# First attention: three score banks, one bank of value sums, projections five batches ahead

**Profiler page.** The page is one execution under the profiler, slowest core; times in us unless marked ns, Lnnn a source line. Parts: engine busy times, 40 slices in busy tenths (PEclk is TensorE's granted clock), DMA queues, the critical chain, the costliest instruction groups (busy, mean ns, idle before and its releaser), DMA issues. The chain is left out here.

```text
span 1126.5 us, 22030 instructions
## 1 busy us (share of the span) xinstructions
PE 801.7 (71%) x6146; PEld 541.8 (48%) x6147; DVE 779.0 (69%) x2011; ACT 559.5 (50%) x1472; POOL 509.1 (45%) x590
## 2 busy tenths in 40 slices
PE   2588888888772866601668888857239999999930
PEld 1223333332271655400335555536128999999930
DVE  7888878886357222228768888834987888888748
ACT  2046666667522433314268888842125566565612
POOL 5624434440013777733314445312144666667634
PEclk9569999999955999955779999965559999999975
DMA  7846665662061333341000000003912222222339
GB/s 236 182 100 125 135 133 125 127 132 40 2 229 32 95 102 102 103 144 62 7 15 15 22 14 14 0 1 118 431 73 68 89 91 90 88 84 93 84 105 305
DMA packets 107017, 113.06 MB, mean 100 GB/s; under 512 B 10705, under 2 KB 97633, under 8 KB 106209
## 3 DMA queue, kind: packets, MB, share of 16 engines
q1 hardware_dynamic: 91056, 76.46, 24.6%
q0 software_dynamic: 12288, 33.57, 9.8%
q10 hardware_dynamic: 3616, 2.36, 0.9%
HBM read 76.12 MB, written 36.24 MB: 100 GB/s over the span
## 5 line engine op out<-in xcount | busy, mean ns | idle before, releaser
L547 DVE TENSOR_REDUCE a_nm<-a_psA 128x2 f32<-128x512 f32 x256 | 167.9, 687 | 39.8 <-PE a_psA L645 37.1
L491 ACT ACTIVATE a_E<-a_psB 128x512 f32<-128x512 f32 x256 | 145.9, 597 | 89.4 <-PE a_psB L680 66.2
L1868 PE MATMUL L_t_psG<-L_t_xT,L_t_wtile 128*128 128x128 f32 x1280 | 159.2, 278 | 2.0 <-ACT L_t_xT L1696 1.9
L1868 PEld LDWEIGHTS L_t_psG<-L_t_xT,L_t_wtile 128*128 128x128 f32 x1280 | 153.6, 193 | 14.0 <-issue 9.9
L1666 POOL DMA_INDIRECT L_results<-L_t_y,L_target x128 | 127.5, 996 | 72.0 <-DVE L_t_y L1823 53.2
L1660 POOL DMA_INDIRECT L_t_x<-L_normed,L_source x128 | 124.4, 972 | 58.5 <-PE L_t_psX L1856 31.1
L680 PE MATMUL a_psB<-a_qstk,a_kstk 60*128 60x256 bf16 x512 | 97.2, 282 | 29.9 <-DMA a_kstk<-a_stack 11.3
L899 POOL TENSOR_TENSOR a_kexp<-a_kT,a_headmask 128x1024 f32<-128x1024 f32 x32 | 60.0, 1897 | 110.6 <-DVE a_kT L1073 84.9
L645 PE MATMUL a_psA<-a_kstk,a_qstk 60*128 60x256 bf16 x512 | 105.3, 300 | 5.9 <-DVE a_nm L547 3.3
L965 ACT ACTIVATE a_E<-a_S,a_nmax 128x128 f32<-128x128 f32 x256 | 98.8, 389 | 2.4 <-DVE a_rden L1102 2.4
L1723 ACT ACTIVATE L_t_wtile<-L_wup 128x1024 f32 x80 | 83.5, 1046 | 23.0 <-issue 13.9
(11 more groups left out here) (243 smaller groups left out, 1693.8 us busy)
## 6 DMA issues: line engine op xcount, KB each, us to landing
L_c_rows<-L_results SPq DMA_DIRECT2D x24, 512.0 KB, 4.7
a_stack<-a_hi SPq DMA_DIRECT2D x32, 192.0 KB, 2.4
a_qstk<-a_stack SPq DMA_DIRECT2D x32, 192.0 KB
a_kstk<-a_stack SPq DMA_DIRECT2D x32, 192.0 KB
a_stack<-a_mid SPq DMA_DIRECT2D x32, 128.0 KB, 2.1
L_normed<-L_r_xn SPq DMA_DIRECT2D x2, 2048.0 KB, 8.3
L_wdown<-in_L_down SPq DMA_DIRECT2D x1, 4096.0 KB, 35.0
L_wup<-in_L_up SPq DMA_DIRECT2D x1, 3072.0 KB, 15.9
```

Source lines behind the costliest of these rows:

```text
L491: nc.scalar.activation(E[:, c % 8], psB[c % 2][:], ACT.Exp, scale=SCALE0).then_inc(b_exp, 1)
L547: nc.vector.tensor_reduce(nm[:, v, tt, 4 * k + e:4 * k + e + 3:2], psA[c % 2][:], AX.X, ALU.max, negate=True).then_inc(a_max, 1)
L1868: last = nc.tensor.matmul(psG[b.u][:, f * P:f * P + P], wtile[:, b.u % 2, k, f * P:f * P + P], xT[:, b.u % 2, k, :], start=(k == 0), stop= ...
```

**Starting point.**

| what | us |
|---|---|
| time, median of 3 runs | 1131.38 (1130.9 to 1132.33) |
| the profiled execution: time | 1128.2 |
| the profiled execution: span | 1126.5 |
| TensorE busy over the span | 801.7 (71%) |
| VectorE busy | 779.0 (69%) |
| ScalarE busy | 559.5 (50%) |
| GpSimd busy | 509.1 (45%) |
| first-pass maxima (VectorE, 256 of 687 ns) | 167.9 |
| exponentials (ScalarE, 256 of 597 ns) | 145.9 |
| second-pass scores (TensorE, 512) | 97.2 |
| first-pass scores (TensorE, 512) | 105.3 |
| weighing of values (TensorE, 1024) | 84.3 |

**Reference program.**

```python
q = jnp.einsum('oc,bct->bot', Wq, target) + bq[None, :, None]
k = jnp.einsum('oc,bcs->bos', Wk, source) + bk[None, :, None]
v = jnp.einsum('oc,bcs->bos', Wv, source) + bv[None, :, None]
# 16 heads of 8, 256 targets, 256 sources
dot = jnp.einsum('bhdt,bhds->bhts', q, k) / math.sqrt(HEAD_DIM)
mask = target_mask[:, :, :, None] * source_mask[:, :, None, :]
dot = mask * dot - (1.0 - mask) * NEG
amap = jax.nn.softmax(dot, axis=-1) * mask
out = jnp.einsum('bhts,bhds->bhdt', amap, v)
x = x + jnp.tanh(g_xattn[0]) * out
```

**Modification.** The two banks of value sums become one (psND), and the freed bank is a third one of first-pass scores. Chunk c of batch j uses bank (16 j + c) mod 3, and TensorE waits for the maxima of three chunks before. The transposes of the raw sums and those back go to the bank of the projections (psQK, now also called turned). The first weighing of a batch waits until the sums of the batch before have been copied out. Queries and keys are projected, biased and split five batches ahead, late in the step (after chunk 13 instead of 9); values stay four ahead, after chunk 14 instead of 13. The loops over batches are written out in this stage on all engines.

```diff
--- before.py
+++ after.py
@@ -28,6 +28,7 @@
 MAXROWS, MASKROWS = 3, 9
 HALF = 64
 U = 4
+SCORE_BANKS = 3
 
 NE = 16
 X_LOADS = 4
@@ -68,15 +69,10 @@
         body(Batch(NB // U - 1, u))
 
 
-def all_batches_first_apart(engine, body):
-
-    for u in range(U):
-        body(Batch(0, u))
-    with engine.Fori(1, NB // U - 1) as t:
-        for u in range(U):
-            body(Batch(t, u))
-    for u in range(U):
-        body(Batch(NB // U - 1, u))
+def batch_by_batch(body):
+
+    for j in range(NB):
+        body(Batch(j // U, j % U))
 
 
 class Memory:
@@ -244,13 +240,14 @@
         rden, gden = m.sb("rden", [P, 2, H0]), m.sb("gden", [P, 2, H0])
         outT = m.sb("outT", [P, 2, P])
 
-        psA = [m.psum(f"psA{i}", [P, 2, D]) for i in range(2)]
+        psA = [m.psum(f"psA{i}", [P, 2, D]) for i in range(SCORE_BANKS)]
         psB = [m.psum(f"psB{i}", [P, 2, D]) for i in range(2)]
         psQK = m.psum("psQK", [P, 2, D])
         psV = m.psum("psV", [P, 512])
         psV2 = psV[:, 0:2 * P].rearrange("p (a b) -> p a b", a=2)
         psN = psV[:, P * 2:P * 3].bitcast(BF16).rearrange("p (a b) -> p a b", a=2)
-        psND = [m.psum(f"psND{i}", [P, 2, D]) for i in range(2)]
+        psND = m.psum("psND", [P, 2, D])
+        turned = psQK
 
         s_stats, s_mv, s_veps, s_rstd, s_xn, s_const = m.sems("stats mv veps rstd xn const")
         weights_loaded, first_mask_spread, mask_spread = m.sems("weights_loaded first_mask_spread mask_spread")
@@ -273,7 +270,11 @@
         block = ctx.enter_context(nc.Block())
 
 
-        AV_FREE, EXP_FREE, ADD_FREE, MAX_FREE = 16, 2, 2, 2
+        AV_FREE, EXP_FREE, MAX_FREE = 16, 2, 2
+
+        def score_bank(b, c):
+
+            return psA[(16 * b.j + c) % SCORE_BANKS]
 
 
 
@@ -363,7 +364,7 @@
                 if not b.ahead(4).known_past(NB):
                     move_stacks(b.ahead(4))
 
-            all_batches(sp, step)
+            batch_by_batch(step)
             sp.wait_ge(keep.weights_loaded, 128)
 
         @block.gpsimd
@@ -432,15 +433,17 @@
             split_max(Batch(0, 1))
 
             def step(b):
-                n2, n4 = b.ahead(2), b.ahead(4)
-                if not n4.known_past(NB):
+                n2, n4, n5 = b.ahead(2), b.ahead(4), b.ahead(5)
+                if b.j == 0:
                     split_qk(n4)
                 if not n2.known_past(NB):
                     split_max(n2)
+                if not n5.known_past(NB):
+                    split_qk(n5)
                 if not n4.known_past(NB):
                     split_v(n4)
 
-            all_batches(pool, step)
+            batch_by_batch(step)
 
         @block.scalar
         def _(act):
@@ -478,12 +481,12 @@
                 act.wait_ge(av_done, b.after(4, 4 + AV_FREE))
                 if not (isinstance(b.t, int) and b.j < 2):
                     act.wait_ge(raw_T, b.after(1, -1))
-                nc.scalar.activation(raw[:, v], psND[v][:], ACT.Copy).then_inc(raw_ready, 1)
+                nc.scalar.activation(raw[:, v], psND[:], ACT.Copy).then_inc(raw_ready, 1)
 
             def step(b):
                 more = not b.ahead(1).known_past(NB)
-                if not b.ahead(4).known_past(NB):
-                    load_context(b.ahead(4))
+                if not b.ahead(5).known_past(NB):
+                    load_context(b.ahead(5))
                 for c in range(H0):
                     act.wait_ge(b_scores, b.after(H0, c + 1))
                     if c % 4 == 0:
@@ -496,16 +499,15 @@
                     if c == 4 and not (isinstance(b.t, int) and b.j == 0):
                         evacuate_raw(before(b))
 
+            load_context(Batch(1, 0))
             write_max(Batch(0, 0))
             act.wait_ge(stack_loaded[0], 128)
             read_max(Batch(0, 0))
-            all_batches_first_apart(act, step)
+            batch_by_batch(step)
             evacuate_raw(Batch(NB // U - 1, U - 1))
 
         @block.vector
         def _(dve):
-            dve.sem_inc(x_added, ADD_FREE)
-
             def split_mask():
 
                 dve.wait_ge(keep.mask_loaded, 16)
@@ -544,13 +546,12 @@
                         dve.wait_ge(nm_parts, b.after(1, MAX_FREE - 1))
                     dve.wait_ge(a_scores, b.after(16, c + 1))
                     tt, e, k = chunk(c)
-                    nc.vector.tensor_reduce(nm[:, v, tt, 4 * k + e:4 * k + e + 3:2], psA[c % 2][:], AX.X, ALU.max,
+                    nc.vector.tensor_reduce(nm[:, v, tt, 4 * k + e:4 * k + e + 3:2], score_bank(b, c)[:], AX.X, ALU.max,
                                             negate=True).then_inc(a_max, 1)
 
 
             def normalise(b):
-                v = b.u % 2
-                ps = psND[v][:].rearrange("p a (h w) -> p a h w", w=2 * HD0)
+                ps = turned[:].rearrange("p a (h w) -> p a h w", w=2 * HD0)
                 dve.wait_ge(raw_T, b.after(1, 1))
                 nc.vector.reciprocal(rden[:], ps[:, :, :, HD0]).then_inc(den_inv, 1)
                 dve.wait_ge(den_inv, b.after(1, 1))
@@ -565,7 +566,7 @@
             def add(b):
                 dve.wait_ge(out_back, b.after(1, 1))
                 xj = keep.x[:, b.j, :]
-                nc.vector.tensor_tensor(xj, psND[b.u % 2][:, 0, :], xj, ALU.add).then_inc(x_added, 1)
+                nc.vector.tensor_tensor(xj, turned[:, 0, :], xj, ALU.add).then_inc(x_added, 1)
 
             def bias_first(u):
                 if u == 0:
@@ -586,29 +587,33 @@
 
             def step(b):
 
-                n2, n3, n4 = b.ahead(2), b.ahead(3), b.ahead(4)
+                n2, n3, n4, n5 = b.ahead(2), b.ahead(3), b.ahead(4), b.ahead(5)
                 if not n2.known_past(NB):
                     maxima(n2, (8, 9))
-                if not n4.known_past(NB):
+                if b.j == 0:
                     bias_qk(n4)
                 if not n2.known_past(NB):
                     maxima(n2, (10,))
-                if not (isinstance(b.t, int) and b.j == 0):
+                if b.j > 0:
                     add(before(b))
                 if not n2.known_past(NB):
                     maxima(n2, (11, 12, 13))
+                if not n5.known_past(NB):
+                    bias_qk(n5)
+                if not n2.known_past(NB):
+                    maxima(n2, (14,))
                 if not n4.known_past(NB):
                     bias_v(n4)
                 if not n2.known_past(NB):
-                    maxima(n2, (14, 15))
+                    maxima(n2, (15,))
                 if not n3.known_past(NB):
                     maxima(n3, range(8))
                 normalise(b)
 
             dve.wait_ge(mask_gated, 1)
-            all_batches_first_apart(dve, step)
+            batch_by_batch(step)
             add(Batch(NB // U - 1, U - 1))
-            dve.wait_ge(x_added, NB + ADD_FREE)
+            dve.wait_ge(x_added, NB)
 
         @block.tensor
         def _(pe):
@@ -621,8 +626,10 @@
             pe.wait_ge(weights_loaded, 96)
 
             def project_qk(b):
-                if not (first_turn(b) and b.u == 0):
-                    pe.wait_ge(qk_biased, b.after(1, 0))
+                if b.j > 0:
+                    pe.wait_ge(qk_biased, b.j)
+                if b.j > 5:
+                    pe.wait_ge(x_added, b.j - 5)
                 if first_turn(b):
                     pe.wait_ge(s_xn, b.u + 1)
                 nc.tensor.matmul(psQK[:, 0, :], wq[:], xn[:, b.j, :], start=True, stop=True)
@@ -642,18 +649,17 @@
 
                 tt, e, k = chunk(c)
                 r, p = rows_of(e), 2 * k + x
-                done = nc.tensor.matmul(psA[c % 2][:, x, :], qstk[r, b.u, p, tt * P:tt * P + P], kstk[r, b.u, p, :],
+                if x == 0 and 16 * b.j + c >= SCORE_BANKS:
+                    pe.wait_ge(a_max, 16 * b.j + c + 1 - SCORE_BANKS)
+                done = nc.tensor.matmul(score_bank(b, c)[:, x, :], qstk[r, b.u, p, tt * P:tt * P + P], kstk[r, b.u, p, :],
                                         start=True, stop=True)
                 if x:
                     done.then_inc(a_scores, 1)
 
             def a_chunk(b, c):
 
-                first = isinstance(b.t, int) and b.j == 0
                 if c == 0:
                     pe.wait_ge(stack_loaded[b.u], b.t * 128 + 128)
-                if not (first and c < 2):
-                    pe.wait_ge(a_max, b.after(16, c - 1))
                 for x in range(2):
                     a_half(b, c, x)
 
@@ -670,10 +676,8 @@
                 if c == 0:
                     pe.wait_ge(max_loaded[b.u], b.t * 32 + 32)
                 pe.wait_ge(b_exp, b.after(16, c - 1 + EXP_FREE))
-                if n2:
-                    if c == 0:
-                        pe.wait_ge(stack_loaded[n2.u], n2.t * 128 + 128)
-                    pe.wait_ge(a_max, n2.after(16, c - 1))
+                if n2 and c == 0:
+                    pe.wait_ge(stack_loaded[n2.u], n2.t * 128 + 128)
                 h = head(c)
                 r = rows_of(h % 2)
                 for st in range(2):
@@ -686,14 +690,14 @@
 
```

(26 more changed lines are left out.)

**Estimate beforehand.** TensorE's 12.9 us a batch was the floor; with 0.55 and 0.5 us of waits, 14.0 instead of 15.1. About 13 us over twelve batches, less 0.5 in each of the last two, perhaps 1 from straight-line code: 1118.5 us (1109 to 1127).

**After the run.** The edit saved 0.65% of the run time.

The changed kernel takes 1123.49 us (median of 20 executions, 1117.04 to 1137.94); the kernel before, timed beside it, 1130.56 us (1127.98 to 1132.33). The ratio is 0.9935, with a 95% interval of 0.9918 to 0.9952. The ratio leaves out the two executions at 1136.66 and 1137.94 us, which are over 1.5% slower than the fastest. So the change brings 7 us, and with it a scatter (1117 to 1132 us without those two) that the kernel before does not have.

A forecast was written before the change was run, and what follows sets the result against it.

The forecast's parts named there:

- A third score bank lets TensorE run ahead, and VectorE's waits for scores can close: First attention: TensorE runs one chunk further ahead, so most of VectorE's 23.3 us in 150 (2.3 a batch) can close.
- The waits for keys go: First attention: projecting queries and keys one batch earlier removes the scores' waits for keys from DRAM, 0.8 us a batch.
- One bank of value sums makes the next batch wait about 0.55 us for the copy, and costs the last two batches 0.5 us each: First attention, TensorE: next sums wait some 0.55 us for the copy's end; the last two batches lose 0.5 us each.
- The transposes moved into the bank of the projections wait only for work done by then: First attention: transposes moved into the projection bank wait only for work already done by then; no size given.
- About 0.5 us of waits for exponentials and maxima, so 14.0 us a batch: First attention: 12.9 us TensorE, 0.55 for the copy and 0.5 of these waits make 14.0 us a batch, from 15.1.
- Straight-line code may give 1 us: First attention: code written straight-line may give 1 us in total.

**Why the prediction was right in its direction, and where a term was mis-sized.**

The prediction was 1118.5 us (1109 to 1127), from 1131: about 13 us less. Measured were 7.1 us less, 1123.5 against 1130.6 timed beside it.

The main cause of the outcome is the moved projection, which does two opposite things. It ends the waits for key stacks: before, TensorE stood 1.2 to 2.1 us for keys coming back from DRAM at the start of seven batches, and three of these waits were followed by a fall of its clock (the seven batches took 15.3 to 17.0 us, the five full ones between them 14.0 to 14.9). None of these waits is left. And it brings the reads of the stacks next to the write of the maxima, which then lands mostly 4.0 to 6.3 us after its issue instead of 1.4 to 2.4. ScalarE, which issues the reads of the maxima between exponentials, stands at that write in six of thirteen batches, and TensorE is then idle for 1.1 to 2.1 us. That this kept the gain at 7 us is shown by two runs: with the same projections but the banks of before (two for scores, two for sums) the kernel took 1127.9 us (ratio 0.9982, 0.9964 to 1.0001); with its stack reads held back by six chunks besides, it took 1113.5 (0.9851).

The same runs divide the 7 us. The moved projection, with the transposes and loops of the change but the banks of before, gains about 2 us, which the interval does not set apart from nothing, because the late write takes back what the keys gave. The swap of banks gains the other 4.4 us of the medians (1127.9 to 1123.5; ratios 0.9982 and 0.9935): 2 us in the opening; for the rest the traces suggest, and no run shows by itself, that ScalarE comes to its reads 0.7 us later with one bank of sums and so stands less for the late write. Writing out the loops of the kernel before, and nothing else, left its waits for keys in and took 1129.3 us, against 1130.1 beside it.

Point by point:

- *A third score bank lets TensorE run ahead, and VectorE's waits for scores can close.* Half right. VectorE's waits for scores were to close for the most part, but fell only from 23.3 to 19.9 us in 150. The 36.8 us in 150 that were read as TensorE waiting for maxima are waits of weight loads, which overlap matmuls; the matmuls waited 6.4 us for maxima. After the change the weight loads waited 35.6 us for exponentials instead, and with two score banks again only 6.8 us for maxima (matmuls 3.7). So that row was no measure of what a bank can win. Taking the bank away made smooth batches 0.4 us longer, the opening 2 us longer, and the kernel 3.5 us slower (1127.0 against 1123.5).
- *The waits for keys go.* Right: 7.7 us in 150 before, none after.
- *One bank of value sums makes the next batch wait about 0.55 us for the copy, and costs the last two batches 0.5 us each.* Right, and shown: the wait is 0.63 us; with a second sum bank (and two score banks in both) a smooth batch was 0.68 us shorter, and the two last intervals 1.6 us together. A smooth batch takes 14.36 us with the banks of the change and 14.06 with those of before, so the swap loses there. It need not: with the reads of the maxima moved from chunk 8 to chunk 12 the banks of the change reached 14.03 us.
- *The transposes moved into the bank of the projections wait only for work done by then.* Right as far as the trace shows: weight loads for them wait 0.2 us each time, as before.
- *About 0.5 us of waits for exponentials and maxima, so 14.0 us a batch.* This is the term that was mis-sized. Smooth batches took 14.36 us, and over eleven batches the average was 14.9: 12.7 busy, 0.63 for the copy, 1.3 for exponentials and 0.2 for the parts of the maxima. Before, the same eleven took 15.3 each, so the gain was 0.4 us a batch instead of 1.1; TensorE waited 13.2 us in 150 for exponentials at its scores, 1.3 us a batch, with batches of 16.7 and 16.9 us where the clock fell behind the gap. Two things were not seen. The projection had stood behind the chunk after which ScalarE issues its two reads (1.46 us) and hid them; with these reads moved to the projection's new place, the batch took 14.03 us instead of the 14.36 of late stack reads alone. And the maxima's write lands late when the reads of the stacks are issued just before it, though another engine issues them.
- *The projections' earlier trip through DRAM costs nothing elsewhere.* This was silently assumed, and it is what failed: the write of the maxima took 5.5 us instead of 2.4 when the stack reads came beside it, and 1.4 us in most batches when they were held back.
- *Straight-line code may give 1 us.* It gave 0.9 us with an interval of -1.0 to 2.7: not to be told from nothing.

Part of the total is luck: in the profiled executions 2.5 of the 6.0 us won by the last copy of sums were won before the first one, for which the forecast has no term of its own.

The Trainium skill, "DMA: Bandwidth & Descriptors", section "Queues, rings and completion order", says that the queues of SyncE and ScalarE have their rings on the same 16 DMA engines, and that a transfer's semaphore increment lands only after every earlier write of that DMA engine, across its queues. The traces fit this: the 24 KB write lands after 1.4 us without stack reads under way and after 5.5 us with them, though another engine issues it. Whether the data or only the semaphore was late, no run here shows.

The scatter is explained in part. With the stack reads held back and the banks of the change, the kernel took either 1114.5 to 1115.3 (three executions) or 1127.1 to 1129.1 us (four), so that its median was no better than the changed kernel's. In one of the slower executions TensorE's clock was 0.50 from 267 us to the end of the stage; the two last intervals took 11.9 us longer than in the changed kernel's profile. With two sum banks, without the wait for the copy, four executions lay within 4 us. Why the clock falls in some executions and not in others after the same wait stays open, and so does how the scatter of the changed kernel divides between falls behind late maxima and a fall at the end: only one of its executions was profiled. That the clock has a part in it is seen in the mean granted clock of each: 0.853 to 0.859 in the eight at 1117.0 to 1120.4 us, 0.836 and 0.839 in those at 1131.4 and 1132.3.

The Trainium skill, "TensorE: Matmul & The Clock Gate", section "HAM oscillation — how this bites in real kernels", describes a kernel in which waits for DMA let the array fall back to its lower clock again and again; the waits in its example are longer than those behind which the clock fell here. The traces show the same pattern behind shorter waits: before, three of seven waits for keys (2.08, 2.12 and 1.56 us) had a fall behind them, and after, two of the waits for exponentials (1.66 and 1.55 us), while one of 2.10 us had none.

**What to carry to other kernels.**

When a transfer moves to another time, look at which other transfers are under way then, above all at short write-and-read-back trips that an in-order compute engine waits for: here holding large reads back by six chunks made a small write land in 1.4 us in most batches instead of about 5. A projection put somewhere else leaves a hole where it hid another engine's pause; move the two together. Judge a bank swap by the smooth batches of the trace and by the median, and ask why they differ: here the swap lost 0.3 us in a smooth batch and gained 4.4 us in the median, probably because it also let ScalarE come later to a write that was late. And before a wait in a profile is taken as time to be won, see whose it is: of the waits for maxima before the change, 36.8 us in 150 were those of weight loads, which run beside matmuls, and only 6.4 those of the matmuls.

**What the runs showed of the hardware.**

- A gap on TensorE cost more than its length where the clock fell behind it. Against a smooth batch of 14.36 us with a gap of 0.72, a batch with a gap of 1.33 us took 14.98, as much longer as the gap; one with a gap of 1.55 us, where the clock then fell to 1.2 GHz, took 16.72, 1.5 us more than the gap accounts for.
- Just after a wait of 0.63 us, and in a stretch in which TensorE had been busy for 5.25 of 6 us, the clock fell and stayed at 0.50 through 31 us in which TensorE had work nearly all the time (17.00 of 17.00 us and 13.80 of 14.00 us busy). Being busy did not bring 2.4 GHz back there, while behind the gaps in the full batches of the changed kernel it was back within about four microseconds, and behind one of 1.98 us, with two and two banks, within about seven.
- A 24 KB write issued by ScalarE landed after 1.4 to 2.4 us in the kernel before and mostly after 4.0 to 6.3 us in the changed one, where SyncE issues the stack reads just before it; held back, they left it at 1.4 us in most batches.
